# Both planes of the convolution ahead of both projections in every step

**Profiler page.** One profiled execution on the slowest core, in us unless ns is written; L12 is line 12 of the kernel. 1 busy time (PEld: TensorE's weight loads), 2 busy tenths in 40 slices (PEclk: granted clock), 3 DMA queues, 4 the chain that ended last, 5 costly groups with the idle time before them and its releaser, 6 DMA issues.

```text
span 3136.2 us, 48541 instructions
## 1 busy us (share of the span) xinstructions
PE 2804.5 (89%) x17480; PEld 1641.1 (52%) x17480; DVE 2747.9 (88%) x3224; ACT 1894.6 (60%) x3282; POOL 1163.7 (37%) x1157
## 2 busy tenths in 40 slices
PE   4688676799999999999999999999999988876599
PEld 2343232455555555555555555555655544544377
DVE  4513999999999999999999999999999999999823
ACT  4667354667575766667575767667676745353254
POOL 3322555535363635455353435354443500000000
PEclk8899988899999999999999999999999999999899
DMA  7776787898989898999989898999989897964521
GB/s 246 265 195 177 197 229 208 238 285 257 299 241 299 245 298 253 278 275 270 283 244 302 246 306 249 294 260 280 271 254 295 232 285 202 281 190 157 189 113 66
DMA packets 420272, 764.73 MB, mean 244 GB/s; under 512 B 42049, under 2 KB 282177, under 8 KB 420033
## 3 DMA queue, kind: packets, MB, share of 16 engines
q1 hardware_dynamic: 395840, 695.55, 77.0%
q10 hardware_dynamic: 24192, 66.07, 5.3%
HBM read 521.62 MB, written 239.86 MB: 243 GB/s over the span
## 4 chain that ended last, share of the span: by engine, by line
issue 44%; POOL 32%; DVE 10%; PE 9%; DMA 2%; ACT 2%; SPq 1%; POOLq 0%; ACTq 0%; DVEq 0%
POOL ln_x L839 10%; POOL lt L834 6%; POOL ln_x L841 6%; POOL lt L835 5%; PE ps_o L574 3%; POOL ln_gt L849 3%; PE ps_x L541 2%; POOL ln_ring L844 2%; DVE hs L992 2%; DVE hs L1029 1%; DVE hs L1011 1%; PE ps_g L541 1%; PE ps_c L541 1%; DVE u_col L1024 1%; DMA xin_scratch<-xs 1%
## 5 line engine op out<-in xcount | busy, mean ns | idle before, releaser
L562 PE MATMUL ps_c<-cb,wc 128*32 128x380 f32 (+1 forms) x9216 | 842.1, 501 | 23.2 <-ACT slot L684 22.6
L834 POOL TENSOR_SCALAR lt<-mv 128x3 f32<-128x3 f32 x192 | 206.1, 1074 | 1270.9 <-DVE mv L974 1270.9
L541 PE MATMUL ps_x<-xt_x,w_in_sb 128*128 128x384 f32 x1536 | 565.9, 513 | 56.0 <-ACT xt_x L728 56.0
L574 PE MATMUL ps_o<-w_out_sb,sg 128*128 128x256 f32 x2016 | 551.1, 406 | 0.0
L541 PE MATMUL ps_g<-xt_g,w_in_sb 128*128 128x384 f32 x1440 | 511.4, 498 | 17.9 <-ACT xt_g L721 16.6
L562 PEld LDWEIGHTS ps_c<-cb,wc 128*32 128x32 f32 x9216 | 267.2, 112 | 478.1 <-issue 428.9
L574 PEld LDWEIGHTS ps_o<-w_out_sb,sg 128*128 128x128 f32 x2016 | 439.8, 258 | 70.8 <-issue 29.0
L541 PEld LDWEIGHTS ps_x<-xt_x,w_in_sb 128*128 128x128 f32 x1536 | 285.6, 195 | 324.6 <-issue 113.9
L743 ACT ACTIVATE ps_g<-ps_g,more 128x384 f32<-128x384 f32 x336 | 172.5, 552 | 382.1 <-PE ps_g L541 382.1
L721 ACT ACTIVATE xt_g<-ps_g,cols 128x384 f32<-128x384 f32 x336 | 206.8, 666 | 313.9 <-PE ps_g L535 313.7
L541 PEld LDWEIGHTS ps_g<-xt_g,w_in_sb 128*128 128x128 f32 x1440 | 259.6, 189 | 261.1 <-issue 94.0
(11 more groups left out here) (107 smaller groups left out, 3978.4 us busy)
## 6 DMA issues: line engine op xcount, KB each, us to landing
tab<-ratio_scratch SPq DMA_DIRECT2D x386, 384.0 KB, 5.1
cb<-xin_scratch SPq DMA_DIRECT2D x768, 192.0 KB, 5.4
xin_scratch<-xs SPq DMA_DIRECT2D x192, 384.0 KB, 5.8
xa<-in_x_dram SPq DMA_DIRECT2D x182, 384.0 KB, 5.0
xg<-in_x_dram SPq DMA_DIRECT2D x181, 384.0 KB, 6.1
scan_scratch<-slot SPq DMA_DIRECT2D x84, 768.0 KB, 7.9
sg<-scan_scratch SPq DMA_DIRECT2D x168, 384.0 KB, 4.3
out_dram<-xg ACTq DMA_DIRECT2D x168, 384.0 KB, 5.0
```

The costliest lines, as they stand in the source:

```text
L541: ins = pe.matmul(ps_t[:, j, 0:JOB], w_in_sb[:, k, first + j * P:first + (j + 1) * P], src[:, k, :], start=(k == 0), stop=(k == KH - 1))
L562: ins = pe.matmul(acc[b][WIDE * g:WIDE * (g + 1), :, lo:hi], wc[:, j, g, dw + 1, b, :], cb[e][:, g, :, lo + dw:hi + dw], start=(dw == 0), ...
L574: ins = pe.matmul(o, parts[k].rearrange("c (p i) -> c i p", i=TILES)[:, t, :], w_out_sb[:, k, :], start=False, stop=(k == KH - 1))
L834: pool.tensor_scalar(lt[:, 0, :], mv[:, :, 1], 1.0, LN_EPS, ALU.mult, ALU.add).then_inc(ln_step, 1)
```

**Timings so far.**

| | before |
|---|---|
| median of the runs | 3142.84 us |
| profiled execution, its own time | 3138.01 us |
| its span in the profile | 3136.2 us |
| TensorE (PE) busy | 2804.5 us, 89% |
| VectorE (DVE) busy | 2747.9 us, 88% |
| ScalarE (ACT) busy | 1894.6 us, 60% |
| GpSimd (POOL) busy | 1163.7 us, 37% |
| mean granted TensorE clock | 0.969 |

**Computes.**

```python
h = (x - mu) * rsqrt(var + LN_EPS) * ln_g + ln_b
x_in, gate = split(h @ w_in + b_in, 2)              # w_in: 256 x 512
gate = sigmoid(gate)
u = silu(depthwise_conv_3x3(x_in, conv_w) + conv_b)
seq_row, seq_col = u by rows, u by columns          # 9216 tokens each
bid(s) = 0.5 * (scan(s) + flip(scan(flip(s))))      # scan: r[t] = a * r[t-1] + b * s[t], times c, plus d * s[t]
y = 0.5 * (bid(seq_row) + bid(seq_col)) * gate
out = x + y @ w_out + b_out
```

**Change tried.** In every step that convolves, TensorE issues plane 0 and plane 1 one behind the other, before the projection of the gate and that of x; before, plane 1 stood between the two projections except in the last step. On ScalarE, the silu of plane 0 moves from behind the tanh to ahead of it, and the silu of plane 1 moves from the next step (behind the evictions of the transposed tiles) to behind the tanh of its own step. The arithmetic is the same.

```diff
@@ TensorE @@
                     if conv:
-                        conv_plane(n, 1 - par, s, e, 0)
-                    if conv and s == PER_UNIT - 1:
-                        conv_plane(n, 1 - par, s, e, 1)
+                        for b in range(2):
+                            conv_plane(n, 1 - par, s, e, b)
                     if gate:
                         pe.wait_ge(g_evac, finished(gg))
                         project(ps_g, xt_g, D, g_proj)
-                    if conv and s < PER_UNIT - 1:
-                        conv_plane(n, 1 - par, s, e, 1)
                     if x:
@@ ScalarE @@
-                    if conv and s > 0:
-                        silu(n, 1 - par, s - 1, 1)
                     if conv:
                         for c in EARLY.get(s, ()):
                             copy_rows(n, 1 - par, c, scan)
-                    if conv and s == PER_UNIT - 1:
+                    if conv:
                         silu(n, 1 - par, s, 0)
-                        silu(n, 1 - par, s, 1)
+                        if s == PER_UNIT - 1:
+                            silu(n, 1 - par, s, 1)
                     if gate:
...
                     if conv and s < PER_UNIT - 1:
-                        silu(n, 1 - par, s, 0)
+                        silu(n, 1 - par, s, 1)
```

**Outcome.** The kernel needs nearly the same time, 0.2% more.

The change made the kernel 0.2% slower: 3146.18 us in the median of 22 runs against 3140.95 us in the median of 22 runs of the kernel before on the same chips; the ratio is 1.002, with a 95% interval from 1.0011 to 1.0029. The prediction had forecast a loss of 25 us, about five times what was measured.

What follows compares the result with a forecast made beforehand. The prediction took the time as set by how far TensorE and VectorE, both nearly always busy, may run ahead of each other. It summed 3142.8 + 23 + 5 - 3 = 3168 us, range 3141 to 3200 us.

Steps and rivals of the forecast that it cites:

- 23 us lost in the 11 full periods: Full periods: TensorE, with 0.49 us of room left, stalls for VectorE's uneven load; 2.13 us lost per period, 23 us.
- 5 us lost in periods 13 and 14: Periods without x's projection: TensorE idles about 2 us a step before the output projection, VectorE sets the pace; 5 us lost.
- 3 us gained: Planes' 23.2 us of waits for a silu, 22.6 for ScalarE, mostly outside the full periods: 3 us counted as gain.
- within 0.3%: Whole kernel's time within 0.3% of before: chance 0.18, against 0.10 for faster and 0.72 for slower.
- one lost room of 2.13 us in each period: Full periods: TensorE's 2.62 us to spare before the output projection shrinks by plane 1's 2.13 us, counted once per period.
- The extra of these steps: VectorE's column adds in each period's third quarter: estimated 1 us extra in a step, about 3 us in the quarter.

**Why the prediction was wrong.**

The change moves, in every step, plane 1 of the convolution ahead of the gate's projection on TensorE, and on ScalarE plane 0's silu ahead of the tanh and plane 1's silu from the next step into its own. The prediction said 3168 us, from 3142.8 us: 23 us lost in the 11 full periods, 5 us lost in periods 13 and 14, 3 us gained. Measured were 3146.18 us against 3140.95 us, 0.2% slower (1.0011 to 1.0029). The direction was right, the size was not. The time lies inside the stated range of 3141 to 3200 us, but by luck: a loss was priced far too low in one place and forecast where there was a gain in another, and the two misses nearly cancel. The outcome itself, within 0.3%, had been given a chance of 0.18.

**Main cause of the outcome.** The slowdown is made wholly in periods 13 and 14, which have no projection of x: from gate product to gate product they took 309.8 us before and 332.4 us after, 22.6 us more. With the new order left out of these two periods alone the kernel took 3122.85 us (ratio 0.9956), and with it in these two alone 3161.79 us (ratio 1.0075). 17.1 us of the 22.6 are TensorE's lower granted clock behind the idle gaps that the new order leaves there, and 5.5 us are a step that has become a closed loop. Up to period 13 the change gains 17.7 us in the traces, and behind period 14 it loses 1.8; the medians show the 5 us that are left.

**Periods 13 and 14: TensorE idles about 2 us in each step, VectorE sets the pace, 5 us lost.** This step failed. The idle time was right (2.11 us measured), but VectorE does not set the pace: its own idle time in these two periods rose from 4.9 to 25.8 us. The pace is that of a closed loop, and the term was mis-sized, 22.6 us instead of 5, above all because it left out the clock. After those 2.11 us of idle time the granted clock falls in many steps, to 0.64 in one output projection, which then takes 4.7 us instead of 3.1, and the step 14.4 us instead of 12.8. The clock was below 0.7 in 14 of the 24 output projections of these periods, and in 5 of 24 before the change. With three useless matmuls in the gap the clock stayed at 1.00, periods 13 and 14 took 315.3 us and the kernel 3128.81 us (ratio 0.9972). So 17.1 us of the 22.6 are the clock, and only 5.5 us are left for the loop of output projection, transpose, planes, projection, tanh and product, measured against a kernel whose own clock was 0.97 there. The trace of the kernel before showed a hint: between 2600 and 2780 us the granted clock was 0.95, where it was 0.99 to 1.00 in the full periods. The Trainium skill describes this in "TensorE: Matmul & The Clock Gate", section "HAM oscillation — how this bites in real kernels": where every pass of a loop leaves TensorE waiting for a DMA, the gate throttles it anew each time, and the matmuls behind the wait start at half rate. The trace agrees on the slower rate, with 1.90 us against 1.08 us for the same two matmuls, but not on each time: behind equal gaps of 2.11 us some output projections were slow and others not.

**Full periods: less room between the gate's projection and the output projection, TensorE stalls for VectorE's long steps, one lost room of 2.13 us in each period, 23 us lost.** This step failed in its sign: the full periods took 1900.1 us, 12.2 us less than the 1912.3 before. TensorE does stall more for the gate product, 53.6 us against 18.9, but nearly all of it in steps 7 to 9 of a period, of which 7 and 8 take 15.7 us because VectorE's adds are long. There VectorE sets the pace in either kernel (15.67 us before, 15.66 after), so a stall of TensorE there is idle time that cost nothing, and not a debt that comes back. The extra of these steps had been estimated at 1 us; 15.67 us against TensorE's own 14.09 is 1.6 us. The evidence was read over too wide a stretch as well: of the 60.4 us of TensorE's wait between 700 and 2800 us, 41.5 lie behind 2440, nearly all in the two periods without x. A loss of the kind that was forecast is seen in a single step of twelve, the first, which grew from 14.74 to 15.75 us; equal code differs there by 0.5 us, but VectorE's wait for the tanh behind it grew from 0.67 to 1.91 us. TensorE gets the gate's normalized tile late there, and the tanh now stands behind plane 1 as well.

**Left out of the sum: a shorter step on TensorE.** Where TensorE paces the step, two planes in one block and two projections in one block take 0.33 us less than the four apart (13.76 us a step instead of 14.09). The last step of each period has this order already in the kernel before, and there the two projections took 5.26 us, in place of 5.46 us apart: the saving could have been read ahead. I took TensorE's work as unchanged because the instructions were.

**ScalarE's silus: some of the 23.2 us that planes wait for a silu, 3 us gained.** This term was mis-sized. It is the larger gain: with the silus moved and TensorE's order left as before, the kernel took 3117.12 us (ratio 0.9935). It is also what makes TensorE's half bearable: with TensorE's order alone, plane 1 waited in nearly every step for a silu behind two evictions (112 waits in 1840 us), and the kernel took 3193.42 us (ratio 1.0184). On top of the moved silus, TensorE's order costs 22 us in periods 13 and 14 and next to nothing in the full ones (1897.5 us without it, 1900.1 with it, while equal code differed by 3 to 4 us between traces): its 0.3 us in each of steps 3, 4, 5 and 10 are given back in the first and the last. The start gained too: the first gate product came at 587.5 to 594.6 us in the four traces with the silus moved there, and at 597.7 to 602.2 us in the three without. As TensorE's order is the same in both before the gate sets in, this gain, some 8 us between the means of the two groups, can only be ScalarE's.

**Not settled.** How the moved silus gain 15 us in the full periods is seen only in part. About 5 us of them lie in step 10 (14.59 to 14.13 us), the step in which the weight loads of a plane waited 0.9 us for a silu in each of the 11 periods; with the silus moved they no longer wait there. About 4 us lie in step 0, no more than equal code differs there; the granted clock was 0.9 in three of the eleven steps 0 before, and in one with the silus moved. The 5 us of steps 1 and 3 stay open. ScalarE's wait for the normalization numbers of GpSimd, in steps 7 to 9, fell from 31.9 to 8.1 us with the silus moved and to 4.3 us with the whole change (600 to 2440 us), where GpSimd was no faster (its multiply took 2.76 us in the mean of steps 6 to 8 before, 2.80 with the whole change, 2.08 with the silus alone). Whether that wait delayed anything wasn't tested.

**What to carry to other kernels.**

Moving work from behind a producer to ahead of it makes no engine's work longer, but it can close a loop. List, for every stage that runs the code, the prologue and epilogue included, what is still left between a result and its consumer: the stage that lacks a part may have nothing. Price an idle gap on TensorE twice, once as time and once as the slower clock behind it; here the second was three times the first. And when a change touches two engines, price each half by itself and both together: here they were worth -0.65%, +1.8% and +0.2%.

**What the runs showed of the hardware.**

- With an idle gap of about 2.11 us on TensorE in each step of 12.8 us or more, the granted clock was 0.92 over the two periods and fell below 0.7 in 14 of 24 output projections; it was 1.00 in all 24 once the gap was filled. In the two slowest, behind gaps of 3.6 us, it was 0.50 (1.2 GHz), and the projection took 5.74 us instead of 3.11.
- The length of the gap alone didn't decide it: in the kernel before, one output projection ran at 0.64 behind a gap of 1.84 us, and another at 1.00 behind 3.43 us.
- A change between matmuls with weights 32 columns wide in four column groups and full-width ones cost TensorE an estimated 0.17 us, half of the 0.33 us that a step without idle time gained by two such changes fewer.
- GpSimd's multiply of the normalization numbers, on 3 elements a lane, took 0.97 us or less in nearly all other steps of the full periods. In the three steps of a period with VectorE's turned adds it took 3.0 us in 18 of 33 cases and 4.7 us in 6 of 33 (kernel before).
